# A chunked state-space scan inside a six-layer kernel: three matrix products take all 128 rows and columns instead of 64

## What was changed

The new state (L1660) is computed for 128 columns of the turned B and C instead of the 64 of B, so its lower 64 rows hold products with C. The state, its decayed copy and the tiles that hold them have 128 rows. `cT` has 128 rows, with rows 64 to 127 set to zero once, by two memsets of VectorE at the start of the block (the other engines wait for them with the rest of the initial work, hence `PADS`). The products of B and C (L1644) and of C and the carried state (L1668) run over 128 rows, of which the lower 64 meet zeros.

```diff
-PADS = 6
+PADS = 8
...
-                carry_dec = t("carry_dec", [STATE, INNER])
+                carry_dec = t("carry_dec", [P, INNER])
...
-                    carry = [tt(f"carry{k}", [STATE, INNER]) for k in range(2)]
+                    carry = [tt(f"carry{k}", [P, INNER]) for k in range(2)]
...
-                    bT = bcT[0:STATE]
-                    cT = [tt(f"cT{p}", [STATE, SEQ]) for p in range(2)]
+                    cT = [tt(f"cT{p}", [P, SEQ]) for p in range(2)]
...
-                    bs = [tt(f"bs{p}", [P, BT, STATE]) for p in range(2)]
+                    bs = [tt(f"bs{p}", [P, BT, P]) for p in range(2)]
...
-                                    last = pe.matmul(bank[6][:, c * P:(c + 1) * P], bT[:, c * P:(c + 1) * P], cT[p][:, c * P:(c + 1) * P],
+                                    last = pe.matmul(bank[6][:, c * P:(c + 1) * P], bcT[:, c * P:(c + 1) * P], cT[p][:, c * P:(c + 1) * P],
                                                      start=True, stop=True)
...
-                                    pe.matmul(bank[5][0:STATE, 0:INNER], bs[r][:, c, :], xdec[:], start=True, stop=True).then_inc(state_done, 1)
+                                    pe.matmul(bank[5][:, 0:INNER], bs[r][:, c, :], xdec[:], start=True, stop=True).then_inc(state_done, 1)
...
-                                    act.activation(bs[p][:], tiles(bank[4][:])[:, :, 0:STATE], ACT.Copy).then_inc(x_copied, 1)
+                                    act.activation(bs[p][:], tiles(bank[4][:]), ACT.Copy).then_inc(x_copied, 1)
...
-                                        act.activation(cT[p][:], bcT[STATE:], ACT.Copy).then_inc(c_ready, 1)
+                                        act.activation(cT[p][0:STATE], bcT[STATE:], ACT.Copy).then_inc(c_ready, 1)
...
-                                    loop(v.tensor_tensor(heads(carry_dec[:]), heads(carry[(c - 1) % 2][:]), by_head(elast, c, STATE), ALU.mult))
-                                    v.tensor_tensor(carry[c % 2][:], carry_dec[:], bank[5][0:STATE, 0:INNER], ALU.add).then_inc(state_ready, 1)
+                                    loop(v.tensor_tensor(heads(carry_dec[:]), heads(carry[(c - 1) % 2][:]), by_head(elast, c), ALU.mult))
+                                    v.tensor_tensor(carry[c % 2][:], carry_dec[:], bank[5][:, 0:INNER], ALU.add).then_inc(state_ready, 1)
                                 else:
-                                    v.tensor_copy(carry[0][:], bank[5][0:STATE, 0:INNER]).then_inc(state_ready, 1)
+                                    v.tensor_copy(carry[0][:], bank[5][:, 0:INNER]).then_inc(state_ready, 1)
...
+                        for p in range(2):
+                            v.memset(cT[p][STATE:], 0.0).then_inc(pads, 1)
```

More of the change, by code:

```diff
@@ L1759, in heads, with by_head @@
                                 return ap.rearrange("p (h d) -> p h d", h=MH)
-                            def by_head(tab, c, parts=P):
-                                return tab[0:parts, bass.ds((g * BT + c) * MH, MH)].unsqueeze(2).broadcast_to([parts, MH, MP])
+                            def by_head(tab, c):
+                                return tab[:, bass.ds((g * BT + c) * MH, MH)].unsqueeze(2).broadcast_to([P, MH, MP])
                             def decayed(c):
```

## The program it belongs to

```python
zxbcdt = u @ W_in1.T                      # u: layer-normed x
A_t = softplus(dt) * -exp(A_log)          # 4 heads
xBC = prelu(causal_conv(xBC, conv_w) + conv_b)      # 256 + 64 + 64 channels, 4 taps
x, Bmat, Cmat = xBC[..., :256], xBC[..., 256:320], xBC[..., 320:]   # state size 64
# _ssd, chunks of 128 tokens, 4 chunks in a sequence, head size 64:
Y_diag = einsum('bcln,bcsn,bhcls,bcshp->bclhp', C, B, Lmat, X)
states = einsum('bcln,bhcl,bclhp->bchpn', B, decay_states, X)
Y_off  = einsum('bcln,bchpn,bhcl->bclhp', C, carried_states, exp(A_cumsum))
out = layer_norm(gelu(u @ W_in2.T) * (Y_diag + Y_off)) @ W_in3.T
```

## Baseline

| | |
|---|---|
| median of three runs | 1265.53 us (1261.73 to 1265.72) |
| profiled execution, its own time | 1267.03 us |
| its span | 1265.2 us |
| busy in the span: PE, PEld | 906.1 us (72%), 758.9 us (60%) |
| busy in the span: DVE, ACT, POOL | 668.7 us (53%), 492.5 us (39%), 591.5 us (47%) |
| the scan block, by the trace | about 775 to 968 us of the span |
| L923, DVE COPY 128x512 f32 | 445 ns each |
| L1719, ACT ACTIVATE mamba_bs 128x256 | 381 ns each, x8 |
| L740, ACT ACTIVATE 128x512 | 597 ns each |

### Profiler output for the unedited kernel

How to read it: one execution, slowest core, us unless ns; L and a number is a source line. 1 busy time by engine, 2 the same in 40 slices (tenths; PEclk the granted TensorE clock), 3 DMA queues, 4 the chain that set the end, 5 groups by cost and what they waited for, 6 DMA issues and landing times. The chain is left out here.

```text
span 1265.2 us, 21934 instructions
## 1 busy us (share of the span) xinstructions
PE 906.1 (72%) x5928; PEld 758.9 (60%) x5929; DVE 668.7 (53%) x2378; ACT 492.5 (39%) x989; POOL 591.5 (47%) x557
## 2 busy tenths in 40 slices
PE   4029926855018849998899185999996789998891
PEld 4016725744006746798789174777764767987891
DVE  6763338875763446044343622777885851343443
ACT  4004524636004624344344044445441754343450
POOL 1027863100027862567775304666770016477754
PEclk9559968979558969999999587999995989999996
DMA  5944620000005620222221500000001002222227
GB/s 176 399 165 117 125 36 9 1 1 1 0 19 127 121 31 16 56 72 79 78 84 51 135 1 0 1 1 0 0 1 67 1 7 64 57 79 76 84 61 208
DMA packets 92490, 82.47 MB, mean 65 GB/s; under 512 B 12960, under 2 KB 84384, under 8 KB 91136
## 3 DMA queue, kind: packets, MB, share of 16 engines
q1 hardware_dynamic: 71936, 52.68, 15.1%
q0 software_dynamic: 20480, 28.91, 8.4%
HBM read 42.30 MB, written 39.25 MB: 64 GB/s over the span
## 5 line engine op out<-in xcount | busy, mean ns | idle before, releaser
L1102 POOL DMA_INDIRECT token_y<-b_y,b_goes_to x142 | 139.7, 984 | 93.5 <-ACT b_y L747 62.4
L656 PE MATMUL bank<-b_bxT,b_bw 128*128 128x128 f32 x1136 | 154.6, 279 | 26.3 <-DVE b_bxT L929 26.2
L656 PEld LDWEIGHTS bank<-b_bxT,b_bw 128*128 128x128 f32 x1136 | 137.8, 192 | 34.7 <-DVE b_bxT L929 34.6
L665 PE MATMUL bank<-w2B,b_hT 128*128 x1136 | 150.6, 276 | 0.0
L1096 POOL DMA_INDIRECT sorted_b<-xn,b_pos x128 | 126.8, 991 | 38.8 <-issue 36.6
L665 PEld LDWEIGHTS bank<-w2B,b_hT 128*128 128x128 f32 x1136 | 138.0, 192 | 0.6
L740 ACT ACTIVATE b_hT<-bank 128x512 f32<-128x512 f32 x142 | 84.8, 597 | 114.2 <-PE bank L656 107.7
L929 DVE COPY b_bxT<-bank 128x128 f32<-128x128 f32 x142 | 40.9, 288 | 139.2 <-PE bank L649 139.2
L1096 POOL DMA_INDIRECT sorted_a<-xn,a_pos x32 | 31.2, 974 | 130.9 <-DVE a_pos L876 121.4
L747 ACT ACTIVATE b_y<-bank,b_gate_in 128x128 f32<-128x128 f32 x142 | 52.1, 367 | 58.7 <-PE bank L665 57.1
L923 DVE COPY b_bw<-w1B 128x512 f32 x142 | 62.8, 445 | 15.6 <-issue 11.2
(11 more groups left out here) (481 smaller groups left out, 2180.6 us busy)
## 6 DMA issues: line engine op xcount, KB each, us to landing
b_rows_in<-sorted_b SPq DMA_DIRECT2D x142, 65.0 KB, 1.9
b_got<-token_y SPq DMA_DIRECT2D x32, 256.0 KB, 5.4
a_rows_in<-sorted_a SPq DMA_DIRECT2D x78, 64.5 KB
slot_y<-a_y SPq DMA_DIRECT2D x78, 64.0 KB, 2.3
sorted_b<-xnT SPq DMA_DIRECT2D x4, 1170.0 KB, 19.6
w1B<-in_b_w SPq DMA_DIRECT2D x2, 2048.0 KB, 16.3
sorted_a<-xnT POOLq DMA_DIRECT2D x4, 645.0 KB, 16.2
slot_y<-xnT SPq DMA_DIRECT2D x3, 832.0 KB, 17.1
```

What stands on the lines that cost most here:

```text
L656: last = pe.matmul(bank[2 + q][:, c * P:(c + 1) * P], bw1[k % DEEP][:, c * P:(c + 1) * P], bxT[q][:], start=True, stop=True)
L665: last = pe.matmul(bank[6 + q][:, 0:D], hT[q][:, c * P:(c + 1) * P], w2[:, bass.ds(e, 1), c, :], start=(c == 0), stop=(c == NC - 1))
L1102: pool.indirect_dma_start(token_y, bass.IndirectOffsetOnAxis(ap=goes_to[j % GROUP][:], axis=0), y[j % GROUP][:], None) \
```

## A guess before measuring

TensorE was taken to bound the scan's full stages. About 10 us saved there, against about 0.9 us of memsets and ScalarE's wider copies (0.2 us each, with slack), was summed to 9.5 us off; predicted 1256 us, range 1248.5 to 1263.

## Measured

New time over old: 0.9939, so faster.

The changed kernel takes 1256.80 us (median of six runs, 1255.37 to 1257.79) against 1265.62 us for the kernel before beside it (1261.73 to 1268.26). The ratio is 0.9939, with a 95% interval of 0.9924 to 0.9953: 8.8 us faster. The profiled execution has a span of 1254.4 us, where the one before had 1265.2 us.

The account below looks back on a forecast made before the run.

Parts of the forecast that it names:

- TensorE limits the stage: Full stages of the scan: TensorE is the limit, matmuls busy 19.64 of 20 us at granted clock 1.00.
- The seams cost time, not the products: Between products of 64 and 128 rows or columns, weight loads stop overlapping; idle gaps of 0.33 and 0.39 us should go.
- The size of each seam: Savings: C-state product 0.15 + about 0.2 us, state product about 0.3, group of B and C about 0.35.
- Half of it turns into waiting: Between third convolution and GpSimd's masks, savings of a state product and two C-state products become waiting, 0.21 us before.
- 1.2 to 1.5 us left in a stage, about 10 us in all: What each of seven full stages keeps of 2.0 to 2.3 us once the mask wait takes its share.
- the 15 us given as the most: Upper bound before waits: 2.0 to 2.3 us saved in each of seven full stages.
- Cost of the memsets: Two added memsets, priced by a 445 ns VectorE copy, cost about 0.9 us against the gain.
- The other side of the forecast: Gaps are semaphore handling and stay; wider loads add 2.5 us, memsets and copies 1.5: 1269.5 us; slower: chance 0.05.

## Looking back

### Why the prediction was right, and where its sums were off

The words first. A stage of the scan handles one sequence of 512 tokens, in four chunks. The state product makes a chunk's new state (L1660 before), the C-state product multiplies C with the carried state (L1668), the group of B and C are four products (L1644), the head products are those of the weights with x (L1664), the turn is a transpose by TensorE (L1637), and the decay products read GpSimd's masks (L1652).

The main cause of the 8.8 us: a product that uses 64 rows or 64 columns of the array, between products that use 128 by 128, had its weight load start only when the matmuls ahead were through, and the next product's load waited likewise. In the kernel before, the turn behind a C-state product had its first load and its first matmul start together, at 889.59 us; in the changed kernel the load starts at 883.38 us, 0.21 us ahead of the matmul. With all products full-sized, 17.4 us of idle weight-load time over six stages are gone. Undoing the three kinds of product one at a time brought 0.24, 0.43 and 0.33 us of a stage back, 1.00 us of the 1.19 us that the whole change saves in a stage.

- **TensorE limits the stage.** Right for the kernel before: its matmuls were busy 19.64 of 20 us at a granted clock of 1.00, and a shorter path on TensorE did shorten the stage, from 21.80 to 20.61 us.
- **The seams cost time, not the products.** Right. The group of B and C took 0.96 us for its eight loads with 64 rows and 0.97 us with 128, but 0.39 us more from the product ahead of it to the one behind it. The Trainium skill, TensorEngine Tiling (Array Packing), Key Properties, says that a change of tiling mode drains TensorE. The trace agrees as far as it can show it: with the C-state product over 64 rows the next load sits idle for 0.33 us, with 128 rows not at all.
- **The size of each seam.** Right within 0.06 us. The C-state product was put at 0.35 us. With it alone put back to 64 rows, from the first load of the head products to the load behind the turn took 2.16 us instead of 1.87 us, so it costs 0.29 us. The group of B and C was put at 0.35 us and cost 0.39 us. The state product was put at 0.3 us where VectorE doesn't hold it up. With it alone put back to 64 columns, from the first load of the convolution ahead of it to the C-state product took 4.58 us, against 4.23 us full-sized with VectorE's and GpSimd's work shortened: 0.35 us, nearly all of it ahead of the product (3.11 against 2.79 us). Three, three and one of these make 2.31 us in a stage, where 2.0 to 2.3 us was forecast. With the waits for other engines shortened in both kernels the change saved 2.08 us: waits for VectorE still took up half of the last C-state product's part and 0.06 us of the first state product's.
- **Half of it turns into waiting.** Right in kind and place. From the decay product ahead of the third convolution to the decay product that waits for GpSimd's masks a stage took 9.23 us before and 9.22 us after, though a state product and two C-state products in it lost their seams; the wait for the masks grew from 0.21 to 0.83 us in the stage shown. All of the 1.19 us came from the first two convolutions and chunks, 12.58 us before and 11.39 us after. With VectorE's product with u and its statistics cut to a quarter of the columns, and half of GpSimd's masks of one chunk left out, the change was worth 15.8 us (1258.90 to 1243.08 us) instead of 8.8 us. What was not forecast is how much VectorE's part grows: TensorE's weight loads stood idle for the decayed x for 5.1 us over six stages instead of 4.3 us, and cutting VectorE's work alone made a stage of the changed kernel 0.47 us shorter.
- **1.2 to 1.5 us left in a stage, about 10 us in all.** The sums are off. By the forecast's own terms a state product and two C-state products are 1.0 us, which leaves 1.0 to 1.3 us of 2.0 to 2.3; seven stages of that are 7 to 9 us, and the 15 us given as the most are 14 to 16. Measured were 1.19 us in a stage and 8.4 us in seven full stages. The stage that has a convolution alone gave 0.2 us. The last scan, which has no convolution beside it, gave nothing, 22.7 us before and 22.8 us after: there TensorE waits on VectorE and back, mostly at the lower clock level.
- **Cost of the memsets.** Put at 0.9 us. They took 1.03 us and moved ScalarE's first instruction of the block by 1.2 us (1.81 us behind the block's first VectorE instruction instead of 0.62). ScalarE's wider copy took 595 ns instead of 381 ns, and no wait for it shows.

The forecast was 9.5 us off, the medians show 8.8 us, and the block itself shows 7.3 us in the two profiled runs. The interval of the ratio, 5.9 to 9.6 us, holds all three, so that 9.5 lies near 8.8 is in part luck: with its own terms added up right the forecast would have been 6 to 8 us, nearer to what the block shows.

The other side of the forecast, that the gaps were semaphore handling and would stay, did not come about: where a product was full-sized the gap was gone, with the same semaphores. Its price was added up wrongly too: 0.9 us of memsets and eight copies of 0.2 us are 2.5 us, not 1.5.

### What to carry to other kernels

Look for idle time of the weight loads that is put down to issue, right behind or ahead of a product with 64 rows or columns among full-sized ones: here each such product or group cost 0.29 to 0.39 us on TensorE, and computing it full-sized with zeros or unused rows cost 1.2 us once, for the memsets. The idle time of the loads overstates what the seams cost, since loads otherwise run ahead of their matmuls: it was 2.9 us in a stage, for seams of 2.3 us. Price a seam from a load well ahead of it to a load well behind it. Then ask which wait comes next. Here the waits for GpSimd's masks and VectorE's operands took 0.9 of the 2.1 us. With VectorE's work shortened a stage of the changed kernel went from 20.61 to 20.14 us, and with GpSimd's masks shortened too to 19.27 us, so shortening the mask chain is what makes the rest of the change worth having.

### What the runs showed of the hardware beyond what was expected

- One instruction of VectorE got slower in the changed kernel, where a stage is 5% shorter. Its product with u took 872 ns before and 976 ns after (mean of the 16 in the loop), the other 16 took 580 and 690 ns, in the view of groups of the changed kernel:

```profile
L1794 DVE TENSOR_TENSOR mamba_u<-mamba_u,mamba_ytmp 128x256 f32 x16 | 15.6, 976 | 2.3
...
L1794 DVE TENSOR_TENSOR mamba_u<-mamba_u,mamba_ytmp 128x256 f32<-128x256 f32 x16 | 11.0, 690 | 0.5
```

  That is 3.4 us more VectorE time (23.2 to 26.6 us) for the same instruction. Its shortest took 424 ns in both kernels. In the last scan, where GpSimd has no work left, it took 420 to 430 ns each time in both kernels. That GpSimd is what slows it in the loop is argued from that, and no run shows it.

- Full-sized weight loads run while full-sized matmuls over the same 128 rows are in flight. The timeline of the changed kernel, matmuls of the C-state product and weight loads of the turn behind it:

```profile
883.11 0.65 PE L1667 MATMUL bank<-mamba_carry,mamba_cT 128*128 128x256 f32 x2
...
883.59 0.60 PE L1636 MATMUL bank<-table,mamba_bcT 128*128 128x128 f32 x4
```

  The turn's first load starts at 883.38 us, 0.27 us after the first of the C-state product's two matmuls began and 0.21 us ahead of its own first matmul. The Trainium skill, TensorE: Matmul & The Clock Gate, Part 3, says in its list of what overlaps that a weight load overlaps with matmuls in flight only when the row group differs; for full-sized products this trace shows otherwise, and the measurement decides. In the kernel before, with 64 rows in the C-state product, each product's matmuls start with its first load:

```profile
888.96 0.70 PE L1668 MATMUL bank<-mamba_carry,mamba_cT 64*128 64x256 f32 x2
889.59 0.65 PE L1637 MATMUL bank<-table,mamba_bcT 128*128 128x128 f32 x4
```

  The loads start at 888.96 and 889.59 us too, so the turn's load comes 0.63 us behind that product's first load instead of 0.33 us.

- TensorE's clock fell sooner at the end. In the kernel before, the last stage kept a granted clock of 0.98 to 1.00 (2.4 GHz) until 948 us, 4 us behind the last wait for masks, and then had 0.50 (1.2 GHz). In the changed kernel it was 0.61 in the window that starts 2 us behind that wait, and 0.50 from there on:

```profile
core 0: us, PE busy (x) PEld busy (x) DVE busy (x) ACT busy (x) POOL busy (x), PEclk, DMA share, GB/s
935.04:937.00 1.96, 0.74 (x2) 0.30 (x2) 1.86 (x5) 0.60 (x1) 1.96 (x2) 1.00 0.00 0
937.00:939.00 2.00, 0.98 (x2) 0.84 (x3) 2.00 (x3) 0.00 (x0) 2.00 (x3) 0.61 0.00 0
939.00:941.00 2.00, 2.00 (x10) 1.97 (x9) 0.80 (x3) 0.00 (x0) 1.30 (x1) 0.50 0.00 0
```

  In the 3.96 us of the first two windows TensorE was busy for 1.72 us. This may be why the last scan gave nothing back; that was not tried.
